# Input laid out by the host, one statistics instruction for two node blocks, and a new order of steps

## The edit

The host passes five more arrays: `x` by partitions, `x` turned, the adjacency turned and by partitions, W0 turned, and the vectors as columns. PE no longer turns the mask or `x` for layer 0, and ScalarE copies the int32 adjacency straight into `maskT`. PE reads the turned `x` from its own ring of loads. The mask product in the scores takes `minus_big` as the weights and 256 columns at once. One bn_stats reads both blocks of a graph by turns, so that its two halves (even and odd elements) are the two blocks; bn_aggr and its memset are gone, and the variance step takes the sum of squares as it stands. The scale UP is carried in the values from layer 2 on. `seen` is noted per team. The lists of ORDER and BANKS are new for every engine, and the weight loads on the SP queue come after nine steps in place of four.

```diff
 # loads
+                    sp.dma_start(xT_in(u)[:, :], x_turned[u]).then_inc(fast_xT_in[u % (XT_IN * H)], 16)
-                    sp.dma_start(adj_in(u)[:, :, :], adj_blocks[u]).then_inc(fast_adj_in[u % (ADJ * H)], 16)
+                    sp.dma_start(adj_in(u)[:, :, :], adj_turned[u]).then_inc(fast_adj_in[u % (ADJ * H)], 16)
-                    sp.dma_start(x_in(u)[:, :, :], x_blocks[u]).then_inc(fast_x_in[u % (X_IN * H)], 16)
+                    sp.dma_start(x_in(u)[:, :, :], x_laid[u]).then_inc(fast_x_in[u % (X_IN * H)], 16)
 # ScalarE
-                    nc.scalar.activation(maskT(u)[:, :, :], place("maskT", u).bitcast(BF16).rearrange("p (b n) -> p b n", b=NB), ACT.Identity,
-                                         bias=1.0, scale=-1.0).then_inc(fast_act[k], 1)
+                    act.wait_ge(fast_adj_in[u % (ADJ * H)], loaded(u, ADJ))
+                    nc.scalar.copy(maskT(u)[:, :, :], adj_in(u)[:, :, :]).then_inc(fast_act[k], 1)
...
-                    nc.scalar.activation(hi(u)[:, :, :], xs(u)[:, :, :], ACT.Copy, scale=UP).then_inc(fast_act[k], 1)
+                    nc.scalar.activation(hi(u)[:, :, :], xs(u)[:, :, :], ACT.Copy).then_inc(fast_act[k], 1)
 # DVE
-                for u in graphs(n):
-                    dve.wait_ge(fast_dve[k], at("dve", "raw", u))
-                    dve.wait_ge(seen_step, SEEN.index(u) + 1)
-                    nc.vector.tensor_tensor(seen[:, :, :], seen[:, :, :], raw(u)[:, :, :].bitcast(I32), ALU.bitwise_or).then_inc(seen_step, 1)
+                dve.wait_ge(fast_dve[k], at("dve", "raw", final(n)))
+                dve.wait_ge(seen_step, SEEN.index(n) + 1)
+                nc.vector.tensor_tensor(seen[:, :, :, :], seen[:, :, :, :], raw_pair(n).bitcast(I32), ALU.bitwise_or).then_inc(seen_step, 1)
...
             def statistics(l, n, k):
                 for u in graphs(n):
                     dve.wait_ge(fast_dve[k], at("dve", f"res{l}", u))
-                    for b in range(NB):
-                        last = nc.vector.bn_stats(fstats[:, u, b, :], fres(u)[:, b, :])
-                    last.then_inc(fast_dve[k], 1)
-
-            def moments(l, n, k):
-                dve.wait_ge(fast_dve[k], at("dve", f"stats{l}", final(n)))
-                nc.vector.memset(wait_carrier[:, k:k + 1], 0.0)
-                for u in graphs(n):
-                    for b in range(NB):
-                        last = nc.vector.bn_aggr(fmv[:, u, b, :], fstats[:, u, b, :])
-                    last.then_inc(fast_dve[k], 1)
+                    nc.vector.bn_stats(fstats[:, u, :, :].rearrange("p b k -> p (b k)"), fres(u)[:, :, :].rearrange("p b d -> p d b")).then_inc(fast_dve[k], 1)
...
-                    nc.vector.scalar_tensor_tensor(out=lo(u)[:, :, :], in0=xs(u)[:, :, :], scalar=UP, in1=hi(u)[:, :, :],
-                                                   op0=ALU.mult, op1=ALU.subtract).then_inc(fast_dve[k], 1)
+                    nc.vector.tensor_tensor(lo(u)[:, :, :], xs(u)[:, :, :], hi(u)[:, :, :], ALU.subtract).then_inc(fast_dve[k], 1)
 # PE
-            def transposed_mask(l, n, k):
...
                 for u in graphs(n):
                     bank_free(f"h{l}", u)
-                    pe.wait_ge(fast_act[k], at("act", f"xT{l}", u))
+                    if l == "0":
+                        pe.wait_ge(fast_xT_in[u % (XT_IN * H)], loaded(u, XT_IN))
+                    else:
+                        pe.wait_ge(fast_act[k], at("act", "xT1", u))
...
-                nc.tensor.matmul(place(f"h{l}", n * H)[:, 400:400 + H * NB], top[:, n:n + 1].to_broadcast([H * NB, P]), ident[0:H * NB, 0:H * NB],
-                                 start=True, stop=True).then_inc(fast_pe[k], 1)
+                nc.tensor.transpose(place(f"h{l}", n * H)[:, 400:400 + H * NB], top[:, n:n + 1].to_broadcast([H * NB, P]), ident[0:H * NB, 0:H * NB]).then_inc(fast_pe[k], 1)
...
-                        for b in range(NB):
-                            last = nc.tensor.matmul(place("score", u)[:, c * N + b * P:c * N + (b + 1) * P], raw(u)[:, b, c * P:(c + 1) * P], minus_big[:, :],
-                                                    start=False, stop=b == NB - 1)
+                        last = nc.tensor.matmul(place("score", u)[:, c * N:(c + 1) * N], minus_big[:, :], raw(u)[:, c, :], start=False, stop=True)
```

The start of the two PE lists:

```diff
-        "maskT:0 xT0:0 h0:0 dT0:0 maskT:1 top0:0 xT0:1 rows0:0 h0:1 out0:0 dT0:1 maskT:2 xT0:2 top0:1 xT1:0 h0:2 h1:0 "
+        "h0:1 dT0:1 top0:1 h0:0 rows0:1 dT0:0 out0:1 top0:0 h0:2 rows0:0 xT1:1 out0:0 dT0:2 h1:1 h0:3 top0:2 dT1:1 "
```

More of the change, by code:

```diff
@@ L1 @@
+import math
 from contextlib import ExitStack
@@ L57 @@
 TEAMS = 16
-X_IN, ADJ, RAW, MASK, XS, FXT, FXTA, VALS, WGT, SG, FRES, XB = 4, 3, 7, 9, 6, 9, 5, 6, 7, 3, 9, 5
+X_IN, XT_IN, ADJ, RAW, MASK, XS, FXT, FXTA, VALS, WGT, SG, FRES, XB = 4, 3, 3, 7, 9, 6, 7, 5, 6, 7, 3, 9, 5
 ORDER = {
     "sp": (
[3 rows of a table removed]
[4 rows of a table added]
     ),
     "pe": (
[20 rows of a table removed]
[17 rows of a table added]
     ),
     "act": (
[18 rows of a table removed]
[17 rows of a table added]
     ),
     "dve": (
[47 rows of a table removed]
[42 rows of a table added]
     ),
     "pool": (
[7 rows of a table removed]
[7 rows of a table added]
     ),
@@ L168 @@
 BANKS = {
[14 rows of a table removed]
-}
-WHOLE = tuple(n + l for n in ("dT", "top", "gains", "logits", "peak", "dmax", "shift", "rsum", "rinv", "var", "center", "pow") for l in "0123") + ("fscale",)
-PHASES = {"maskT": 1, "xT0": 1, "h0": H, "rows0": 1, "out0": H, "xT1": 1, "h1": H, "rows1": 1, "out1": H,
[12 rows of a table added]
+}
+WHOLE = tuple(n + l for n in ("dT", "top", "gains", "logits", "peak", "dmax", "shift", "rsum", "rinv", "var", "center", "pow") for l in "0123") + ("fscale", "seen")
+PHASES = {"h0": H, "rows0": 1, "out0": H, "xT1": 1, "h1": H, "rows1": 1, "out1": H,
           "xT2": 1, "score": H, "out2": 1, "agg": 1, "out3": 1}
@@ L221, in counts @@
     return found, value
+UP_SQUARE = UP * UP
 COUNTS = {"pe": counts("pe"), "act": counts("act"), "dve": counts("dve", apart=("seen",)), "pool": counts("pool")}
@@ L255, with res_gnn_kernel @@
 HELD_BEFORE = holders()
-def res_gnn_kernel(nc, x, adj, W0, a_src0, a_dst0, W1, a1, a2_0, a2_1, a2_2, a2_3, bias2, adj3, W3, bias3, out):
+def res_gnn_kernel(nc, x, adj, W0, a_src0, a_dst0, W1, a1, a2_0, a2_1, a2_2, a2_3, bias2, adj3, W3, bias3, x_laid, x_turned, adj_turned, W0_turned, vector_columns, out):
     B, N, D = x.shape
@@ L284, in res_gnn_kernel @@
         w_nat = sb("w_nat", [P, 2, D])
-        a_row = sb("a_row", [4, P])
-        a_col = sb("a_col", [P, 2, 2])
+        columns = sb("columns", [P, 8])
         a_rep = sb("a_rep", [P, 2, P])
@@ L294, in res_gnn_kernel @@
         wd_rep = sb("wd_rep", [P, 2, P])
-        a2 = sb("a2", [P, 4])
+        a_col = columns[:, 0:4].rearrange("p (l k) -> p l k", l=2)
+        a2 = columns[:, 4:8]
         w3 = sb("w3", [P, R, D])
         bias = sb("bias", [P, 2, NB, D])
+        bias_up = sb("bias_up", [P, NB, D])
         banks = bank("banks", [P, 8, 512])
@@ L312, in res_gnn_kernel @@
         ps_xw = banks[:, 6:8, :]
-        ps_w = [banks[:, 6, 0:HC], banks[:, 7, 0:HC]]
+        ps_w = banks[:, 7, 0:HC]
+        ps_c = banks[:, 6, 0:2]
         def ring(name, depth, shape, dt=F32):
@@ L323, in res_gnn_kernel @@
         adj_in = ring("adj_in", ADJ, [P, NB, N], I32)
-        raw = ring("raw", RAW, [P, NB, N], BF16)
+        xT_in = ring("xT_in", XT_IN, [P, N])
+        raw_all = sb("raw_all", [P, RAW * H, NB, N], BF16)
         maskT = ring("maskT", MASK, [P, NB, N], BF16)
@@ L342, in res_gnn_kernel @@
         fscale = sb("fscale", [P, B, NB])
-        fstats = sb("fstats", [P, B, NB, 6])
-        fmv = sb("fmv", [P, B, NB, 2])
+        fstats = sb("fstats", [P, B, NB, 3])
         fcenter = sb("fcenter", [P, B, NB])
@@ L347, in res_gnn_kernel, with raw, raw_pair @@
         frstd = sb("frstd", [P, 4, B, NB])
+        def raw(u):
+            return raw_all[:, u % (RAW * H), :, :]
+        def raw_pair(n):
+            return raw_all[:, n % RAW * H:n % RAW * H + H, :, :]
         def vals(u):
@@ L386, in res_gnn_kernel @@
         rstd = sb("rstd", [P, NB])
-        seen = sb("seen", [P, NB, N // 2], I32)
-        seen_off = sb("seen_off", [P, NB, N // 2], I32)
-        seen_bad = sb("seen_bad", [P, NB, N // 2])
+        seen = sb("seen", [P, H, NB, N // 2], I32)
+        seen_off = sb("seen_off", [P, H, NB, N // 2], I32)
+        seen_bad = sb("seen_bad", [P, H, NB, N // 2])
         bad = sb("bad", [P, 9])
@@ L398, in res_gnn_kernel @@
         w1_in = sem("w1_in")
-        vectors_in = sem("vectors_in")
-        a_col_made = sem("a_col_made")
-        a_col_set = sem("a_col_set")
+        columns_in = sem("columns_in")
+        w0_turned_in = sem("w0_turned_in")
         weights_in = sem("weights_in")
         fast_adj_in = [sem(f"fast_adj_in_{u}") for u in range(ADJ * H)]
+        fast_xT_in = [sem(f"fast_xT_in_{u}") for u in range(XT_IN * H)]
```

(181 more changed lines are left out.)

5 lines of the change are left out of this document (removed), and 206 rows, old and new, of tables (BANKS, ORDER).

## The computation

```python
# x (32, 256, 128) f32, adj (32, 256, 256) int32
for W, a_s, a_d in ((W0, a_src0, a_dst0), (W1, a1[:128], a1[128:])):    # layers 0 and 1
    h = x @ W.T
    e = leaky_relu((h @ a_s)[:, :, None] + (h @ a_d)[:, None, :], 0.2)
    x = layernorm(x + softmax(where(adj == 0, -inf, e)) @ h)
e = leaky_relu((x * a0) @ x.T, 0.2)                 # layer 2; adj == 2, 3, 4 pick a1, a2, a3
x = layernorm(x + where(adj == 1, sigmoid(e), 0) @ x + bias2)
x = layernorm(x + (adj == 1) @ x @ W3[0] + bias3)   # layer 3; other relations likewise
```

## Baseline

| what | value |
|---|---|
| median of three runs | 305.97 us (305.58 to 307.88) |
| profiled execution | 306.1 us, its span 304.3 us |
| DVE busy | 273.3 us (90%) |
| PE busy, weight loads of PE busy | 260.4 us (86%), 232.9 us (77%) |
| ACT (ScalarE) busy | 238.0 us (78%) |
| POOL (GpSimd) busy | 120.9 us (40%) |
| PE, turning `x_in` (L1011, 64 matmuls) | 10.8 us |
| PE, `minus_big` times `raw` (L1049, 128 matmuls of 128 columns) | 17.6 us |
| PE, `maskT` by `fxTa` (L1059, 128 matmuls of 256 columns, bf16) | 16.9 us |
| DVE, `wait_carrier` memsets (L804, 64) | 3.8 us |
| DMA | 17.92 MB, mean 59 GB/s |
| chain that ended last | DVE 46%, PE 20%, ACT 16%, issue 6%, DMA 4%, POOL 3% |

### One profiled run, no edit

How to read it: one execution, slowest core, us unless ns; L and a number is a source line. 1 busy time by engine, 2 the same in 40 slices (tenths; PEclk the granted TensorE clock), 3 DMA queues, 4 the chain that set the end, 5 groups by cost and what they waited for, 6 DMA issues and landing times.

```text
span 304.3 us, 7127 instructions
## 1 busy us (share of the span) xinstructions
PE 260.4 (86%) x2089; PEld 232.9 (77%) x2089; DVE 273.3 (90%) x1412; ACT 238.0 (78%) x692; POOL 120.9 (40%) x135
## 2 busy tenths in 40 slices
PE   1889979899998999889978979999899878888750
PEld 1778868799888899689878878799798767776640
DVE  2459999999999999999989989999999999997980
ACT  1245734988989759998978996795899987999871
POOL 0001102504355123454554633423354575296850
PEclk9999999999999999979999979999999999999995
DMA  7797512113012230041321010111001000201122
GB/s 212 72 251 208 175 44 69 30 34 107 0 38 70 71 103 3 1 140 37 107 69 38 0 34 4 34 37 38 0 2 37 0 3 0 54 17 37 37 78 64
DMA packets 28096, 17.92 MB, mean 59 GB/s; under 512 B 2196, under 2 KB 28056, under 8 KB 28056
## 3 DMA queue, kind: packets, MB, share of 16 engines
...
q10 hardware_dynamic: 296, 0.13, 0.2%
...
## 4 chain that ended last, share of the span: by engine, by line
DVE 46%; PE 20%; ACT 16%; issue 6%; DMA 4%; POOL 3%; SPq 2%; DVEq 0%; ACTq 0%
DVE fstats L799 8%; PE banks L1082 8%; DVE wgt_all L748 8%; DVE fres L791 7%; DMA adj_in<-in_adj 4%; DVE fres L785 4%; ACT xs L612 4%; DVE fmv L807 3%; DVE wgt_all L755 2%; POOL frstd L517 2%; PE banks L1039 2%; DVE seen L707 2%; PE banks L1047 2%; ACT xs L609 2%; DVE fxTa L760 2%
## 5 line engine op out<-in xcount | busy, mean ns | idle before, releaser
L517 POOL TENSOR_TENSOR frstd<-fvar,minus_half 128x4 f32<-128x4 f32 x64 | 71.1, 1117 | 134.8 <-DVE fvar L816 108.9
L513 POOL TENSOR_TENSOR xb<-xs,bias 128x256 f32<-128x256 f32 x64 | 49.6, 789 | 40.9 <-ACT xs L609 27.7
L1082 PE MATMUL banks<-vals_all,wgt_all 128*128 128x129 f32 x512 | 62.4, 276 | 0.3 <-DVE wgt_all L748 0.3
L1082 PEld LDWEIGHTS banks<-vals_all,wgt_all 128*128 128x128 f32 x512 | 59.3, 191 | 0.9 <-issue 0.8
L748 DVE SCALAR_TENSOR_TENSOR wgt_all<-banks,gain,maskT 128x256 f32<-128x256 f32 x128 | 52.6, 474 | 2.9 <-PE banks L1039 2.7
L799 DVE BATCH_NORM_STATS2 fstats<-fres 128x6 f32<-128x128 f32 x256 | 54.7, 277 | 0.0
L612 ACT ACTIVATE xs<-fres,frstd 128x128 f32<-128x128 f32 x128 | 41.0, 405 | 10.8 <-POOL frstd L517 10.4
L551 ACT COPY fxT<-banks 128x256 f32<-128x256 f32 x96 | 31.3, 398 | 11.4 <-PE banks L1011 11.3
L1047 PE MATMUL banks<-fxT,fxTa 128*128 128x256 f32 x128 | 38.6, 402 | 1.9 <-ACT fxTa L578 1.9
L1021 PE MATMUL banks<-w_fast,fxT 128*128 128x130 f32 x256 | 36.1, 286 | 1.8 <-ACT fxT L551 0.7
L1021 PEld LDWEIGHTS banks<-w_fast,fxT 128*128 128x128 f32 x256 | 32.4, 198 | 3.0 <-issue 1.2
...
## 6 DMA issues: line engine op xcount, KB each, us to landing
...
a<-in_L_gnn_a SPq DMA_DIRECT2D x4, 0.5 KB, 3.6
a_row<-in_L_gnn_a_src ACTq DMA_DIRECT2D x1, 0.5 KB
```

The lines of the kernel that those rows point to most:

```text
L513: nc.gpsimd.tensor_tensor(xb(u)[:, :, :], xs(u)[:, :, :], bias[:, int(l) - 2, :, :], ALU.add).then_inc(fast_pool[k], 1)
L517: nc.gpsimd.tensor_tensor(frstd[:, int(l), slot(n), :], fvar[:, int(l), slot(n), :], minus_half[:, :, :], ALU.pow).then_inc(fast_pool[k], 1)
L1082: last = nc.tensor.matmul(place(f"out{l}", u)[:, b * width:(b + 1) * width], wgt(u)[:, c, b * P:(b + 1) * P], (vals if l in "01" else xs)( ...
```

## Expected

DVE was taken to bound the kernel, busy 233.34 of 240 us from 30 to 270 us. 233 + 31 - 3 + 6 = 267 us of span, nearly 2 us more as time; predicted 268 us, range 258 to 280.

## Timing with the edit

New time over old: 0.9018, so faster.

The changed kernel takes 276.16 us (median of 4 runs, 275.74 to 277.2) against 306.08 us before in the same session (305.58 to 307.88): ratio 0.9018, 95% interval 0.8974 to 0.9062. The likeliest time of the prediction was 268 us, its range 258 to 280 us.

The account below looks back on a forecast made before the run.

Parts of the forecast that it names:

- DVE goes from 273 to about 233 us: DVE busy time over the kernel: bn_aggr, memsets, bn_stats and `seen` together save some 40 us.
- 23.6 us for bn_aggr and 3.8 for its memset: DVE statistics: dropping bn_aggr removes 23.6 us and its memsets 3.8 us of DVE work.
- The bn_stats: DVE statistics: one bn_stats over 256 elements costs about 0.35 us, 128 of them 44 us, 10 us less.
- Noting the adjacency per team (`seen`): DVE: `seen` per team saves about 3 us of 14.9.
- 31 - 3 + 6 us: DVE idle time: 31 us before, start 3 to 4 us shorter, waits between balanced engines 5 to 8 us longer.
- The 40 us are on the path: DVE's saving of some 40 us shortens the kernel, but not whole, as three engines then stand within 8 us.
- 260 to about 225 us: PE busy time: falls by the turned mask, turned x, `minus_big` product and `top`.
- 238 to about 228 us: ScalarE busy time: loses a third of the 31.3 us of copies into `fxT`; the mask copy costs the same.
- The turned mask and x: PE: no longer turning the mask saves 11.1 us, no longer turning x 10.8 us.
- the small products with `top`: PE: the products with `top` lose some 5 us.
- The 9 us from the mask product: PE's `minus_big` product: half as many matmuls, at 0.13 us per 256 bf16 columns, save about 9 us.
- The strongest way to the other side: DVE bn_stats adds 25 us, second x load and new order 10 us: about 310 us; chance of slower 0.02.

## Afterwards

### Why the prediction was right, and where it missed

The direction and the range held: forecast 268 us within 258 to 280 us, measured 276.16 against 306.08 us. (The forecast's terms add up to nearly 269 us.) The main cause is the one named, less work on DVE, but only together with the new order. The statistics change is worth 26.0 us in the new order (302.14 us with the old statistics put back, 276.16 with the new ones), and 6.3 us in the old order (305.0 to 298.66), 6.6 us there with the new layout (303.17 to 296.57). The new order is worth 20.4 us with the new statistics (296.57 to 276.16) and nothing clear of the scatter with the old ones (303.17 to 302.14), the layout being new in all four. The changed kernel was timed beside a kernel before of 306.08 us and the others beside one of 305.0 us, so its differences are good to 1 or 2 us. The forecast gave the new order a cost in waits and no gain. That its time is only 8 us off is in part luck: 17 us missed on DVE's work and 11 us missed on DVE's idle time had opposite signs.

**"DVE goes from 273 to about 233 us": mis-sized; it went to 250.5 us.** The forecast added busy times of groups: 23.6 us for bn_aggr and 3.8 for its memset. But the short instructions overlap their neighbours of other groups, so a group's busy time, and the busy time over the count, is more than what goes when the group goes. Four bn_aggr and a memset hold DVE from 65.41 to 65.70 us on the timeline, 0.073 us for each bn_aggr, which makes 19 us for 256 and nothing more for the memsets. The bn_stats gave 0.195 x 2 - 0.335 = 0.055 us per graph and layer, 7 us in place of 10. Noting the adjacency per team (`seen`) took 11.4 against 14.9 us, as forecast. These make 29.5 us, and DVE's busy time fell by 22.8. Some 4.5 us of the rest are the holds of the next paragraph; where the last 2 us went isn't shown. With the statistics alone changed, in the old order, DVE fell from 273.3 to 251.5 us, 4 us less than the 26 us that its two terms make; that difference stays open too.

**Part of DVE's gain was taken beside GpSimd.** The same instructions were now and then held: the low part of the values has a median of 412 ns and a maximum of 955 ns. By the trace's records 19 DVE instructions before, 27 after, ran over 120 ns beyond the median of their group, together 7.9 us before and 12.4 us after, and every one of them lay over a GpSimd instruction, while of all 949 DVE instructions after only 402 did. The rise came with the new order: in the old order it was 7.2 to 7.5 us, with the layout, the statistics or both changed, and in the new order with the old statistics 11.6 us. A step of 8 elements, 0.16 us elsewhere, ended 0.02 us after GpSimd's addition did (changed kernel, timeline):

```profile
110.59 1.43 POOL L521 TENSOR_TENSOR xb<-xs,bias 128x256 f32<-128x256 f32 x2
...
111.30 0.21 DVE L723 COPY logit<-banks 128x4 f32<-128x4 f32 x2
111.44 0.60 DVE L739 TENSOR_TENSOR shift<-logit,dmax 128x8 f32<-128x8 f32 x1
111.96 0.75 DVE L806 BATCH_NORM_STATS2 fstats<-fres 128x6 f32<-128x256 f32 x2
```

The Trainium skill, "SBUF — State Buffer", section "Who interferes with whom", says that a DVE instruction with two SBUF inputs contends with a GpSimd instruction that reads SBUF, and calls their shared ports an exclusive lock; the trace agrees, with the 0.60 us above. Of the 27 held instructions 21 have two SBUF inputs and six have one. No run took the GpSimd work away, so the price is read, not tested.

**"31 - 3 + 6 us" of DVE idle time: wrong in size and sign; it fell from 31.0 to 23.4 us.** The first projection started at 5.82 us in place of 10.25, and from 20 to 200 us DVE was idle for 1.1 us. The forecast let waits grow by 5 to 8 us because three engines would stand close. They do grow where the order is not made for it: with statistics and layout changed and the old order kept, DVE idled for 45.3 us and the kernel took 296.57 us. The new order took those waits away.

**"The 40 us are on the path": only in an order made for them.** With the statistics alone changed, DVE's work fell by 21.8 us and its idle time rose by 14.7 us, PE holding 55% of the chain. Of a saving on the busiest engine less than a third reached the end (298.66 against 305.0 us).

**PE "260 to about 225 us" came to 239.2 us, ScalarE "238 to about 228 us" to 224.5 us.** The turned mask and x went, 11.1 and 10.8 us, and the small products with `top` gave 5.2 us (12.2 to 7.0), as forecast. The 9 us from the mask product did not come: 128 matmuls of 128 columns had a busy time of 17.6 us, 64 of 256 columns have 17.4 us. This term too was read from a group's busy time: start to start, two matmuls of 128 columns held PE for 0.11 us (200.42 to 200.53 us on the timeline before) and one of 256 columns holds it for as long (165.88 to 165.98 us after), about 8 us in either kernel, so there was nothing to save. The remaining 5 us are in products that the change leaves alone: those of the values with the weights went from 62.4 to 65.9 us, the projections from 36.1 to 37.7 us; why isn't shown. What was left off PE did matter, although DVE leads: with 9.5 us of busy time put back on PE, ahead of the projections of layer 0, the kernel took 284.13 us, 8.0 us more, and with copies put back on ScalarE as well 287.12 us. ScalarE gained 5.1 us by 4 table loads fewer, which the forecast did not have.

**The strongest way to the other side, bn_stats by turns at twice the price and a costlier start, did not come.** 256 elements, read 512 bytes apart in turn, held DVE for 0.335 us against 0.195 us for 128 side by side: 0.14 us for 128 elements more. The Trainium skill, "SBUF — State Buffer", section "Door 1: The DMA port swizzle", says that each access which crosses to a new 16-byte line pays a penalty, 4 fp32 being free; here the measurement shows none for DVE, and it decides. The second load of x didn't delay the start either, as the 5.82 us show.

Left open: what the new order would bring with neither statistics nor layout, what an order made for the old statistics would bring, and what a search would find for the kernel with the layout undone.
